# Three wide attentions of an eight-core decoder: value products in 64-column tiles, probability totals added on GpSimd

## The chip, the cores and the metric

The kernel runs on all 8 cores of one Trainium2 chip. The batch has 4 sequences and each of them is given to two cores. The metric is the device time in microseconds of the slowest core, the median over several executions. Engines are named as in the profile: PE is TensorE (PEld its weight loads), DVE is VectorE, ACT is ScalarE, POOL is GpSimd, SP is SyncE.

## What is computed

A decoder of four layers on x (4 x 512 x 128) with a context of 77 rows per sequence. Each layer has a self attention, a cross attention and a feed forward part, in thirteen sublayers in all. Three of the attentions have heads that are 64 wide. Reduced to what matters here they are, for each head h:

```
q = xn @ Wq[:, 64h:64h+64];  k = src @ Wk[...];  v = src @ Wv[...]
p = exp(scale * (q @ k.T) - rowmax)        # keys by queries in the kernel
out_h = (p @ v) / p.sum(over keys)
x = x + concat(out_h) @ Wo
```

- L1_xattn: 16 heads, 512 queries, 512 own keys and 77 context keys (five key tiles, the last with 77 rows)
- L2_xattn: 8 heads, the same keys, the context keys rotated
- L3_attn: 16 heads, causal, and each core computes only its own half of the queries (256), over four key tiles

## The kernel before

The thirteen sublayers run one after the other. Each is one block with a program per engine, so whatever a sublayer loses or gains is added to the whole. The weights of the next sublayer are loaded by SP while the present one computes.

A wide attention (`Attention` with `wide=True`) first normalizes x and transposes it. Then it projects the values of all heads into the SBUF tile `v`. These projections are interleaved with those of the first pair of heads. `plan` then writes out by hand one list of events, and every engine walks through that list in its order and picks out its own part:

- **pair**: q, k and (with context) kc of two heads are projected into one bank (L1281). ACT rounds them into `q_high` and `k_both` and copies them (L1314, L1322, L1324), and DVE subtracts to get the low parts (L1347). They lie in a ring of 6 heads. The kinds of a pair follow each other at consecutive expo events.
- **score**: q by k for one step of tiles (L1480, L1475), in one of two banks. DVE reduces it to the row maxima (L1621, L1612, L1617). PE may write a bank again only when its reduction is done. Scores run two heads ahead of the expo events.
- **guard**: the maxima are transposed on PE (L1499) and DVE copies them as a row into `q_low` (L1635), so that the next product subtracts them.
- **expo**: k by q for one key tile, in one of two banks (L1524 high part, L1526 low part and guard). ACT writes exp of it into one of four tiles of `p` (L1728).
- **value**: `v` by `p` for one head and one step (L1550), two expo events later. Each head has 128 columns in `v`: 64 of values and 64 of ones, which POOL fills once (L1011, L1012; L1015 puts ones into one row of `k_high`). The product so gives 64 rows of output and 64 rows of the sum of p. Heads alternate between two banks, and in an odd head the halves are swapped.
- **lift**: after each head ACT copies 64 rows of sums (L1708) and 64 rows of output (L1710) to SBUF.
- **divide**: for each pair and 128 queries DVE takes the reciprocal of the sums in SBUF (L1653) and multiplies (L1655).

Before the first expo event the ten scores of two heads are computed (four in L3_attn), each with a warming matmul (L550). `probs_free` holds exp n until the value product of exp n-4 is done. DVE computes `ctx_t` at L1827 in the stage's head, and the first projection on PE waits for it.

The thin attentions (8 columns per head) have a plan of their own. Their value products (L1566) are issued for four heads together, each head to its own 32 of the PE's columns and its own 32 rows of the bank.

## Time and profile before

| | |
|---|---|
| median of 3 runs | 1060.83 us (1060.2 to 1061.04) |
| the profiled execution's own time | 1057.69 us |
| its span, slowest core (core 4) | 1055.9 us |
| spans of the 8 cores | 1045.2 to 1055.9 us |
| PE / PEld / DVE / ACT / POOL busy | 922.3 / 562.7 / 624.2 / 508.0 / 39.9 us |
| L1_xattn, in us from the span's start | 315.8 to 528.7 |
| L2_xattn | 735.2 to 852.5 |
| L3_attn | 861.9 to 966.5 |

The span runs from the first to the last instruction of the core. Busy time of PE is modelled at the ends of its matmuls, which overlap each other, so the time that a matmul costs is better read from the start of one to the start of the next. The three stages together are 434.8 us of the span.

### The profile page before, as it was taken

The numbers are of one execution on the slowest core, as the hardware profiler recorded it, in microseconds if no ns is written. First come the engines' busy times: TensorE is split into PE (matmuls) and PEld (weight loads), VectorE is DVE, ScalarE is ACT, GpSimd is POOL, SyncE is SP. The second block draws the span as 40 slices with busy tenths as digits, with TensorE's granted clock in tenths as the row PEclk, the third lists the DMA queues.
The fourth block names the chain that finished last, engine by engine and source line by source line (L and its number), as shares of the span: only waits on it lengthen the run. The fifth ranks groups of instructions, "written<-read, shape, count | busy, mean of one in ns | idle before, by whom it ended". The sixth has DMA issues, their size and how long they took to land. (4 is left out here: it accounts for less than half of the span.)

```text
span 1055.9 us, 13283 instructions; the slowest of 8 cores (1045.2 to 1055.9 us)
## 1 busy us (share of the span) xinstructions
PE 922.3 (87%) x4642; PEld 562.7 (53%) x4669; DVE 624.2 (59%) x1390; ACT 508.0 (48%) x1018; POOL 39.9 (4%) x53
## 2 busy tenths in 40 slices
PE   2999888989988899899978998798789988899988
PEld 1555545644443455456633555486345554677667
DVE  2663573667726566777446763764657554784444
ACT  1466343346644666664422553353466425874432
POOL 3100000000002000000020000000200000001000
PEclk9999897969999899999997999899989998999589
DMA  5000200100000000000010001000000030002100
GB/s 132 1 1 1 84 1 30 66 16 1 1 1 23 1 1 0 1 1 1 1 63 1 1 2 54 1 1 8 1 1 1 1 115 1 1 2 99 71 1 6
DMA packets 3487, 20.87 MB, mean 20 GB/s; under 512 B 657, under 2 KB 1118, under 8 KB 2654
## 3 DMA queue, kind: packets, MB, share of 16 engines
q1 hardware_dynamic: 3422, 20.02, 5.5%
q8 instruction: 39, 0.64, 0.2%
q14 instruction: 26, 0.21, 0.1%
HBM read 19.88 MB, written 0.13 MB: 19 GB/s over the span
## 5 line engine op out<-in xcount | busy, mean ns | idle before, releaser
L1728 ACT ACTIVATE p<-ps 128x512 f32<-128x512 f32 (+5 forms) x212 | 111.6, 533 | 133.0 <-PE ps L1526 97.7
L1621 DVE TENSOR_REDUCE guard_thin<-ps 128x1 f32<-128x512 f32 (+4 forms) x256 | 119.6, 495 | 55.8 <-PE ps L1483 39.9
L1550 PE MATMUL ps<-p,v 128*128 128x512 f32 (+5 forms) x368 | 151.2, 510 | 0.0
L550 PE MATMUL ps<-idle,identity_b 128*128 128x512 bf16 x421 | 128.2, 417 | 14.2 <-PEq L1805 8.2
L1529 PE MATMUL ps<-q_heads,k_parts 128*128 128x512 f32 (+4 forms) x288 | 113.2, 418 | 8.5 <-DVE q_heads L1629 3.1
L1524 PE MATMUL ps<-q_high,k_both 128*128 128x512 f32 (+4 forms) x184 | 110.7, 602 | 2.6 <-DVE q_low L1635 2.4
L1480 PE MATMUL ps<-k_parts,q_heads 128*128 128x512 f32 (+4 forms) x256 | 104.1, 427 | 5.1 <-DVE guard_thin L1621 4.5
L1728 ACT ACTIVATE v<-ps 128x512 f32<-128x512 f32 (+4 forms) x180 | 82.4, 475 | 52.5 <-PE ps L1532 34.8
L1621 DVE TENSOR_REDUCE guard_wide<-ps 128x1 f32<-128x512 f32 (+1 forms) x128 | 81.7, 655 | 21.5 <-PE ps L1480 15.6
L1529 PEld LDWEIGHTS ps<-q_heads,k_parts 128*128 128x128 f32 x288 | 58.1, 204 | 53.8 <-ACT v L1728 32.1
L550 PEld LDWEIGHTS ps<-idle,identity_b 128*128 128x128 bf16 x447 | 45.2, 106 | 63.8 <-issue 36.4
L1480 PE MATMUL ps<-k_both,q_high 128*128 128x512 f32 (+1 forms) x128 | 66.1, 523 | 9.2 <-DVE guard_wide L1621 3.3
L1550 PEld LDWEIGHTS ps<-p,v 128*128 128x128 f32 (+1 forms) x368 | 66.7, 196 | 13.7 <-ACT p L1728 3.4
L1653 DVE RECIPROCAL sums<-sums 128x128 f32<-128x128 f32 x64 | 60.7, 948 | 20.1 <-ACT sums L1708 19.5
L1480 PEld LDWEIGHTS ps<-k_parts,q_heads 128*128 128x128 f32 x256 | 52.7, 207 | 25.2 <-DVE guard_thin L1621 17.6
L1526 PE MATMUL ps<-q_low,k_high 65*128 65x512 f32 (+4 forms) x184 | 66.1, 360 | 0.0
L1566 PE MATMUL ps<-v 128*32 128x512 f32 (+4 forms) x432 | 52.1, 469 | 2.2 <-DVE v L1642 1.6
L1347 DVE TENSOR_TENSOR k_both<-ps,k_both 64x512 fp32r<-64x512 f32 (+1 forms) x56 | 32.2, 575 | 33.1 <-ACT k_both L1314 32.2
L650 ACT ACTIVATE small<-small 128x4 f32<-128x4 f32 (+1 forms) x17 | 3.5, 205 | 99.9 <-DVE small L622 87.1
L1524 PEld LDWEIGHTS ps<-q_high,k_both 128*128 128x128 f32 x184 | 36.4, 198 | 27.1 <-issue 19.0
L1526 PEld LDWEIGHTS ps<-q_low,k_high 65*128 65x128 f32 x184 | 36.1, 196 | 23.7 <-issue 23.7
L1667 DVE RECIPROCAL sums<-ps 128x128 f32<-128x128 f32 x18 | 17.2, 954 | 51.1 <-PE ps L1581 50.9
(337 smaller groups left out, 1564.7 us busy)
## 6 DMA issues: line engine op xcount, KB each, us to landing
gate_up<-in_L_ffn_gate_up SPq DMA_DIRECT2D x1, 2816.0 KB, 15.3
weights_odd<-in_L_ffn SPq DMA_DIRECT2D x1, 2135.0 KB, 10.5
weights_odd<-in_L_attn SPq DMA_DIRECT2D x1, 2113.0 KB, 8.0
weights_odd<-in_L_xattn SPq DMA_DIRECT2D x1, 2050.0 KB, 9.5
weights_odd<-in_L_ffn SPq DMA_DIRECT2D x1, 1540.0 KB, 9.0
weights_odd<-in_L_xattn SPq DMA_DIRECT2D x1, 1359.0 KB, 5.6
weights_even<-in_L_xattn SPq DMA_DIRECT2D x1, 832.5 KB, 4.5
weights_odd<-in_L_attn_g SPq DMA_DIRECT2D x1, 816.5 KB, 4.1
```

Source lines behind the costliest of these rows:

```text
L550: e.matmul(self.ps[:, bank, :], self.identity_b[:, :], self.idle[:, :], start=True, stop=True, skip_group_check=True)
L1347: e.tensor_tensor(low, self.pair_source(kind)[rows, 0:n], high, ALU.subtract).then_inc(s["low"], 1)
L1480: last = e.matmul(bank[:, at:at + m], q[r, qc + qt * 128:qc + qt * 128 + 128], k[r, kc:kc + m], start=True, stop=mask is None, skip_group_ ...
L1524: e.matmul(bank, co.k_both[:, kc:kc + 128], co.q_high[:, qc:qc + m], start=True, stop=False, skip_group_check=True)
L1526: last = e.matmul(bank, co.k_high[0:65, kc:kc + 128], co.q_low[0:65, qc:qc + m], start=False, stop=mask is None, skip_group_check=True)
L1529: last = e.matmul(bank, co.k_parts[:, kc:kc + 128], co.q_heads[:, qc:qc + m], start=True, stop=mask is None, skip_group_check=True)
L1550: last = e.matmul(ps[:, VALUE_BANK + g % 2, first:first + m], co.v[0:keys, self.v_cols(pos, t)], self.probs(n)[0:keys, place], start=opens ...
L1566: last = e.matmul(co.ps[STRIP * i:STRIP * i + STRIP, VALUE_BANK + q // 2, first:first + m], co.v[:, self.v_cols(4 * q + i, t)], self.probs ...
L1621: last = e.tensor_reduce(g[:, qt:qt + 1], bank[:, i * LOCAL:i * LOCAL + m], AX.X, ALU.max, negate=True)
L1653: link(e.reciprocal(sums, sums))
L1667: link(e.reciprocal(sums, moved))
L1728: e.activation(self.probs(n)[0:keys, 0:m], bank, ACT.Exp, scale=self.scale).then_inc(s["probs"], 1)
```

## The change

- The list of events for the wide attentions comes from a new `plan_wide`. Two heads of a pair advance together, the odd one a key tile behind. A value event covers both heads for one step.
- A head has 64 columns in `v`, without ones. A value event issues two products per key tile, one to PE columns and bank rows 0 to 63, the other to 64 to 127, all pairs in one bank.
- POOL adds up the probability tiles of each head into a total (`attend_pool`): per head four additions of 128x512 with five key tiles, and in L3_attn a copy and three additions of parts of 256 columns.
- A new event, total, multiplies both totals of a pair by a 128x64 tile of ones into the second value bank.
- One lift per pair, 128 rows, instead of four of 64 rows; the reciprocal reads the sums from PSUM.
- The guard row is copied by ACT instead of DVE.
- `p` has a ring of 8 tiles instead of 4, and L3_attn a ring of 8 heads instead of 6.
- The kinds of a pair are projected three scores apart (two in L3_attn). Before the first expo only one head's scores and one more are computed, without warming matmuls, and the lead grows to two heads afterwards.
- POOL fills no ones into `v`.

```diff
+WIDE_P, MORE_WIDE_P, TOTALS = 8, 5 * 1024, 7 * 1024
-RING, KEYS = 6, N + 128
+RING, OWN_RING, KEYS = 6, 8, N + 128
...
+        self.ring_heads = OWN_RING if pattern == "own" else RING
-        self.per_group = 1 if wide else 8
+        self.per_group = 2 if wide else 8
-        self.vw = heads * 128 if wide else THIN_V
+        self.vw = heads * 64 if wide else THIN_V
...
+    def plan_wide(self):
+
+        tiles, per_head, kinds = self.step_tiles, len(self.score_steps), self.pair_kinds
+        slots, pairs = [], self.heads // 2
+        for at in range(pairs * len(tiles) + 1):
+            slot = []
+            for odd in range(2):
+                q, i = divmod(at - odd, len(tiles))
+                if 0 <= q < pairs:
+                    slot.append((2 * q + odd, tiles[i]))
+            slots.append(slot)
...
+        gap = 3 if per_head > 2 else 2
+        for pair in range(1, pairs):
+            for k, kind in enumerate(kinds):
+                back = 2 * pair + 1 - self.ring_heads
+                need.append(order.index((back, tiles[-1])) + 1 if back >= 0 else 0)
+                start = 2 * per_head * pair - (len(kinds) - k) * gap
...
+        score(per_head + 1)
+        for slot in slots:
+            for i, (p, t) in enumerate(slot):
+                while guards <= p:
+                    score(done + 1)
+                    guard()
+                ev.append(("expo", p, t))
+                count += 1
+                project()
+                score(per_head + 1 + min(per_head - 1, count) + count * len(scores) // len(order))
+                if i == 0 and len(slot) == 2 or len(slot) == 1:
+                    while waiting:
+                        ev.append(waiting.pop(0))
+                if dividing and dividing[0][0] <= count:
+                    ev.append(dividing.pop(0)[1])
+            for p, t in slot:
+                if p % 2:
+                    waiting.append(("value", p // 2, t))
+                    if t == tiles[-1]:
+                        waiting.append(("lift", p // 2))
+                        dividing.append((count + 5, ("total", p // 2)))
+                        dividing += [(count + 7 + i, ("divide", p // 2, i)) for i in range(self.tiles)]
...
     def probs_free(self, e, n):
...
+        ring = WIDE_P if self.wide else THIN_P
+        if n >= ring:
+            e.wait_ge(self.sub.s["valued"], self.used[self.order[n - ring]])
+            if self.wide:
+                e.wait_ge(self.sub.s["pooled"], self.pooled[self.order[n - ring]])
...
+    def attend_pool(self, e):
+
+        s, count, begun = self.sub.s, 0, {}
+        for pos, tiles, opens in self.totals:
+            numbers = [self.order.index((pos, t)) for t in ([self.step_tiles[0]] if opens else []) + [tiles]]
+            total = self.total(pos)
+            e.wait_ge(s["probs"], max(numbers) + 1)
+            if opens and pos >= 4:
+                e.wait_ge(s["totaled"], pos // 2 - 1)
+            if not opens:
+                e.wait_ge(s["pooled"], begun[pos])
+            if self.pattern == "own":
...
+            else:
+                keys = self.ctx_rows if tiles == ("ctx",) else 128
+                other = self.probs(numbers[0]) if opens else total
+                e.tensor_tensor(total[0:keys, :], other[0:keys, :], self.probs(numbers[-1])[0:keys, :], ALU.add)\
+                    .then_inc(s["pooled"], 1)
+            count += self.total_parts(None)
+            begun[pos] = count
...
-            v = co.v[:, 0:self.ones].rearrange("p (h two c) -> p h two c", two=2, c=128)
-            e.memset(v[:, :, 0, 64:128], 1.0).then_inc(s["filled"], 1)
-            e.memset(v[:, :, 1, 0:64], 1.0).then_inc(s["filled"], 1)
-            e.wait_ge(s["filled"], 2)
             e.memset(co.k_high[64:65, :].bitcast(F32), 1.0).then_inc(s["filled"], 1)
...
+            elif kind == "total":
+                g = step[1]
+                e.wait_ge(s["pooled"], self.pooled[(2 * g + 1, self.step_tiles[-1])])
+                if g:
+                    e.wait_ge(s["finished"], self.tiles * g)
+                for side in range(2):
+                    last = e.matmul(ps[64 * side:64 * side + 64, VALUE_BANK + 1, 0:self.nq], co.ones_wide[:, :],
+                                    self.total(2 * g + side), start=True, stop=True, skip_group_check=True)
+                last.then_inc(s["totaled"], 1)
...
-                    last = e.matmul(ps[:, VALUE_BANK + g % 2, first:first + m], co.v[0:keys, self.v_cols(pos, t)],
-                                    self.probs(n)[0:keys, place], start=opens and t == tiles[0],
-                                    stop=closes and t == tiles[-1], skip_group_check=True)
+                    for side, number in enumerate(numbers):
+                        last = e.matmul(ps[64 * side:64 * side + 64, VALUE_BANK, first:first + m],
+                                        co.v[0:keys, self.v_cols(2 * g + side, t)], self.probs(number)[0:keys, place],
+                                        start=opens and t == tiles[0], stop=closes and t == tiles[-1],
+                                        skip_group_check=True)
                 last.then_inc(s["valued"], 1)
...
-                e.tensor_copy(co.q_low[64:65, qc:qc + self.nq], ps[64:65, TURN_BANK, 0:self.nq]).then_inc(s["guarded"], 1)
...
-                link(e.reciprocal(sums, sums))
+                link(e.reciprocal(sums, ps[:, VALUE_BANK + 1, cols]))
...
+                if self.wide:
+                    qc = self.q_col(u)
+                    e.activation(co.q_low[64:65, qc:qc + self.nq], co.ps[64:65, TURN_BANK, 0:self.nq], ACT.Copy)\
+                        .then_inc(s["guarded"], 1)
+                    continue
...
+                if self.wide:
+                    e.activation(co.o[:, g * N:g * N + self.nq], co.ps[:, VALUE_BANK, 0:self.nq], ACT.Copy)\
+                        .then_inc(s["lifted"], 1)
+                    continue
...
-                e.activation(co.sums[rows, g // 2 % 2, 0:self.nq], bank[other, 0:self.nq], ACT.Copy)\
-                    .then_inc(s["lifted"], 1)
-                e.activation(co.o[rows, g // 2 * N:g // 2 * N + self.nq], bank[rows, 0:self.nq], ACT.Copy)\
-                    .then_inc(s["lifted"], 1)
```

## Rows read from the trace of the kernel before

**Rows 1.** Windows of the three stages: window, its length, busy us (instructions), PEclk, DMA.

```profile
315.80:528.70 212.90, 192.40 (x689) 108.55 (x693) 138.02 (x254) 119.35 (x220) 7.76 (x3) 0.98 0.01 3
735.20:852.50 117.30, 104.79 (x377) 59.50 (x379) 75.53 (x152) 62.07 (x113) 6.91 (x3) 0.96 0.01 2
861.90:966.50 104.60, 91.70 (x543) 68.05 (x545) 68.18 (x139) 64.01 (x140) 0.00 (x0) 0.93 0.03 9
```

**Rows 2.** Timeline of PE in L1_xattn: q projections of two successive pairs.

```profile
395.89 1.02 PE L1281 MATMUL ps<-xt,weights_odd 128*128 128x512 f32 x2
...
418.15 1.02 PE L1281 MATMUL ps<-xt,weights_odd 128*128 128x512 f32 x2
```

**Rows 3.** Timeline of PE in L1_xattn: one full expo, score and value step.

```profile
411.85 0.80 PE L1524 MATMUL ps<-q_high,k_both 128*128 128x512 f32 x1
412.49 0.40 PE L1526 MATMUL ps<-q_low,k_high 65*128 65x512 f32 x1
412.73 0.40 PE L1480 MATMUL ps<-k_both,q_high 128*128 128x512 f32 x1
412.96 1.02 PE L1550 MATMUL ps<-p,v 128*128 128x512 f32 x2
413.42 0.79 PE L1524 MATMUL ps<-q_high,k_both 128*128 128x512 f32 x1
```

**Rows 4.** Timeline of PE in L1_attn (thin): one value product of four heads.

```profile
271.71 0.40 PE L1480 MATMUL ps<-k_parts,q_heads 128*128 128x512 f32 x1
272.04 0.62 PE L1566 MATMUL ps<-p,v 128*32 128x512 f32 x2
...
272.50 0.60 PE L1566 MATMUL ps<-p,v 128*32 128x512 f32 x2
...
273.04 0.50 PE L1529 MATMUL ps<-q_heads,k_parts 128*128 128x512 f32 x1
273.38 0.40 PE L1480 MATMUL ps<-k_parts,q_heads 128*128 128x512 f32 x1
```

**Rows 5.** Groups by line and form, L1_xattn's loop, 335 to 521 us.

```profile
L1621 DVE TENSOR_REDUCE guard_wide<-ps 128x1 f32<-128x512 f32 x64 | 43.0, 688 | 9.2 <-PE ps L1480 8.3
...
L1653 DVE RECIPROCAL sums<-sums 128x128 f32<-128x128 f32 x31 | 29.4, 948 | 9.1 <-ACT sums L1708 8.7
...
L1635 DVE CAST q_low<-ps 1x512 fp32r<-1x512 f32 x16 | 11.0, 689 | 3.2 <-PE ps L1499 2.6
...
L1708 ACT ACTIVATE sums<-ps 64x512 f32<-64x512 f32 x16 | 9.5, 592 | 6.1 <-PE ps L1550 6.0
...
L1655 DVE TENSOR_TENSOR o<-o,sums 128x128 f32<-128x128 f32 x31 | 9.0, 292 | 1.1
```

**Rows 6.** Waits in the same window: total us, times, longest.

```profile
DVE k_both L1347 <- ACT k_both L1314: 16.2, 14, 1.8
...
DVE q_low L1347 <- ACT q_high L1314: 15.6, 7, 2.4
...
PE ps L1281 <- DVE k_both L1347: 5.9, 7, 1.7
...
PE ps L1281 <- DVE q_low L1347: 2.8, 6, 1.2
```

**Rows 7.** Timeline at the head of L1_xattn: DVE and POOL.

```profile
320.68 2.44 DVE L1827 TENSOR_SCALAR ctx_t<-ctx_norm_t,weights_odd 128x77 f32<-128x77 f32 x1
320.82 2.24 POOL L1011 MEMSET v<- 128x2560 f32 x1 [291.30 <-DVE xn L642]
...
325.35 3.30 POOL L1015 MEMSET k_high<- 1x3840 f32 x1
```

**Rows 8.** Timeline of PE in L3_attn.

```profile
916.42 0.43 PE L1499 MATMUL ps<-consts,guard_wide 128*65 128x128 f32 x2 [0.64 <-DVE guard_wide L1621]
...
919.54 0.77 PE L1550 MATMUL ps<-p,v 128*128 128x256 f32 x4
920.14 0.39 PE L1499 MATMUL ps<-consts,guard_wide 128*65 128x128 f32 x2
...
925.52 0.43 PE L1499 MATMUL ps<-consts,guard_wide 128*65 128x128 f32 x2 [0.64 <-DVE guard_wide L1621]
```

More of the change, by code:

```diff
@@ new lines, in plan_wide, with project, score, guard @@
+    def plan_wide(self):
[8 more added lines that the diff above has]
+            slots.append(slot)
+        order = [x for slot in slots for x in slot]
+        scores = [(p, t) for p in range(self.heads) for t in self.score_steps]
+        ready, need = [], []
+        gap = 3 if per_head > 2 else 2
[4 more added lines that the diff above has]
+                start = 2 * per_head * pair - (len(kinds) - k) * gap
+                if pair == 1:
+                    start = 1 + k * (2 * per_head - 1) // len(kinds)
+                ready.append((start, ("pair", kind, pair, len(kinds) * pair + k)))
+        ev, done, guards, count, waiting, dividing = [], 0, 0, 0, [], []
+        def project():
+            while ready and ready[0][0] <= done and need[0] <= count:
+                ev.append(ready.pop(0)[1])
+                need.pop(0)
+        def score(upto):
+            nonlocal done, guards
+            while done < min(upto, len(scores)):
+                project()
+                assert not ready or 2 * per_head * ready[0][1][2] > done
+                ev.append(("score",) + scores[done])
+                done += 1
+                if done > (guards + 1) * per_head or done == len(scores):
+                    guard()
+        def guard():
+            nonlocal guards
+            if guards < self.heads and (guards + 1) * per_head <= done:
+                ev.append(("guard", guards))
+                guards += 1
+        score(per_head + 1)
[3 more added lines that the diff above has]
+                    score(done + 1)
+                    guard()
+                ev.append(("expo", p, t))
+                count += 1
+                project()
+                score(per_head + 1 + min(per_head - 1, count) + count * len(scores) // len(order))
[11 more added lines that the diff above has]
+                        dividing += [(count + 7 + i, ("divide", p // 2, i)) for i in range(self.tiles)]
+        assert not ready and guards == self.heads and done == len(scores)
+        return ev + waiting + [x for _, x in dividing]
@@ new lines, in plan_totals, with total_parts @@
+    def plan_totals(self):
+        self.totals, self.pooled, held = [], {}, {}
+        for pos, t in self.order:
+            first = self.step_tiles[0]
+            if t == first:
+                continue
+            self.totals.append((pos, t, t == self.step_tiles[1]))
+            done = sum(self.total_parts(x) for x in self.totals)
+            self.pooled[(pos, t)] = done
+            if t == self.step_tiles[1]:
+                self.pooled[(pos, first)] = done
+    def total_parts(self, x):
+        return 4 if self.pattern == "own" else 1
@@ L937, in plan @@
             k = e[0]
-            if k in ("pair", "spread", "lift", "divide", "warm", "ka", "move"):
+            if k in ("pair", "spread", "lift", "divide", "total", "warm", "ka", "move"):
                 self.steps.append(e)
@@ L1173, in take @@
             at = self.v_cols(half * 8, t).start
-            dst = co.v[0:m, at:at + 8 * 128].rearrange("p (h two c) -> p h two c", two=4, c=64)[:, :, 0:4:3, :]
-            return copy(dst, bank[0:m, 0:512].rearrange("p (h two c) -> p h two c", two=2, c=64))
+            return copy(co.v[0:m, at:at + 512], bank[0:m, 0:512])
         slot = 4 if t == "ctx" else t
@@ L1294, in pair_room @@
         s = self.sub.s
-        before = 2 * pair + 1 - RING
+        before = 2 * pair + 1 - self.ring_heads
         if before >= 0:
@@ L1538, in attend_tensor @@
                     continue
-                _, pos, tiles, _ = step
-                g = pos // self.per_group
-                e.wait_ge(s["probs"], n + 1)
+                _, g, tiles, _ = step
+                numbers = [self.order.index((2 * g + side, tiles)) for side in range(2)]
+                e.wait_ge(s["probs"], max(numbers) + 1)
                 opens, closes = tiles == self.step_tiles[0], tiles == self.step_tiles[-1]
-                if opens and g >= 2:
-                    e.wait_ge(s["lifted"], 2 * g - 2)
+                if opens and g:
+                    e.wait_ge(s["lifted"], g)
                 for t, place in zip(tiles, self.places(tiles)):
@@ L1623, in attend_vector @@
                     last.then_inc(s["maximum"], 1)
-            elif kind == "guard" and not self.wide:
+            elif kind == "guard" and self.wide:
+                continue
+            elif kind == "guard":
                 u = step[1]
@@ L1732, in output_tensor @@
         co, s, w = self.sub.core, self.sub.s, self.sub.w
-        pairs = self.heads // self.per_group // 2
+        pairs = self.heads // 2 if self.wide else 1
         biased = "bo" in self.sub.at
```

149 lines of the change are left out of this document (46 added, 103 removed).

## The prediction

> **What bounds the kernel now.** I read the windows of the three stages first. They show 434.8 us that the change can touch, with PE at about 0.9 busy and a clock near full [rows 1]. PE's busy time is modelled, so I went to the timeline. In L1_xattn it repeats with the pair of heads: from one q projection to the same one a pair later are 418.15 - 395.89 = 22.26 us [rows 2]. Inside lies a step of expo, score and value of 1.57 us, start to start. The two last intervals before the value product are 0.24 and 0.23 us, one pass of 512 columns. From the value product's start to the next-but-one matmul are 1.57 - 0.24 - 0.23 = 1.10 us, which is the value product and one pass, so the f32 product costs 0.87 us [rows 3]. Ten of them are 8.7 of the 22.26 us.
>
> The rest is not all PE work. The chain of waits shows PE standing before the projections for 8.7 us in seven pairs, 1.2 us per pair [rows 6]. DVE explains it: its busy time in the stage is 138 us, 17.3 per pair with the stage's ends [rows 1], and inside the loop it stands still at the low parts, waiting for ACT's high parts, for 16.2 + 15.6 = 31.8 us, 4.5 per pair [rows 6]. While it stands, the reductions queued behind it don't happen, and PE may not reuse a score bank. So PE work, DVE work and blocked DVE time together make the 22.26 us; no engine is saturated by itself.
>
> **Value products.** There is no 64-column product in the trace. The nearest is the thin one. Four heads' products of 512 columns start at 272.04, their second halves at 272.50, and the next expo at 273.04 [rows 4]: 1.00 us for four heads, where four full-width ones take 3.5. Going in costs 0.33 instead of 0.23 us, coming out 0.34 instead of 0.23. So a two-head step should cost about 1.2 us all told. The ends are that value and no overlap at all, 2 x 0.87 + 0.2 = 1.94 us. I take 1.2, since only the width of the strip differs. Per pair: 10 x 0.87 becomes 5 x 1.2, minus 2.7 us. The total event falls directly behind a value event (count + 5 is an i = 0 slot), so it adds two overlapping products and no new switch, 0.9 us. Net PE work: minus 1.8 us per pair.
>
> In L3_attn, a step of 256 and 64 columns costs 920.14 - 919.54 = 0.60 us [rows 8], four per pair. The new ones are two per pair, each limited by the wider head plus the switch, 0.8 to 0.9 us, plus 0.5 for the total: 2.4 becomes 2.2. That is nothing.
>
> **DVE and ACT.** The guard copies leave DVE: 11.0 us in L1_xattn, 1.4 per pair [rows 5]. ACT takes them at 0.6 each and loses four lifts of 0.59 per pair for one of 0.6 [rows 5], net minus 0.6; it was 119 of 213 us busy [rows 1], so this hides behind PE and DVE. But the guard is now behind ACT's exp. Reciprocals only change their source.
>
> **Stalls.** The projections of a pair are three scores apart instead of one expo, about 5 us. The low parts then finish under other work: I count the 1.2 us of PE stall as gone. DVE still blocks at each of them, and PE offers less cover: per two expo events PE's own work falls from about 3.1 to 2.6 us, while two score buffers remain the only slack. I therefore keep all remaining stalls and add 0.2.
>
> **GpSimd.** The additions are no row of the trace. A memset writes 2560 columns in 2.24 us [rows 7], so 512 written columns take at least 0.45 us; with two read streams and one written in turn, 1.35. I take 1.1. Eight per pair are 9 us beneath 19, hidden by a ring of eight tiles. They decide only above 19.4 / 8 = 2.4 us each, and cost time against before only above 22.26 / 8 = 2.8. The Trainium skill (GPSIMD Engine Reference, section "Elementwise — side-by-side cycle accounting") gives 4497 ns for an addition of 2048 columns; my estimate from it is 1.1 to 1.2 us for 512, and the sum stays the same.
>
> A second effect speaks against the change. L1827 on DVE, 77 columns SBUF to SBUF, lasts 2.44 us and ends with POOL's memset beside it [rows 7]: GpSimd can hold DVE. Four multiplications L1655 and two small minimum operations L1617 per pair read SBUF twice. If each waits half an addition in half of the cases, that is 6 x 0.3 = 1.8 us of DVE per pair; if they aren't held, 0. The Trainium skill (SBUF — State Buffer, section "SBUF: two separate sides") says that such a DVE operation and a GpSimd one that reads SBUF exclude each other for a whole instruction; by it the 1.8 us would apply, and by the memset row alone it stays open. DVE per pair: of the 17.3 us some 1.6 belong to the stage's head and tail (12.5 us of norm, value copies and output in all, my estimate), so 15.7 in the loop, minus 1.4, plus 0 to 1.8, plus up to 4.5 blocked: 18.8 to 20.6. PE: 22.26 - 1.8 - 1.2 + 0.2 = 19.4. I take 19.4, which both allow.
>
> **Ends of the stages.** Before, ten scores and warming products precede the first expo; now six scores: minus 1.5 us each in L1_xattn and L2_xattn. The last pair's tail gets an addition, the total product and loses a lift: plus 1. `ctx_t`: POOL's first memset is now that of `k_high`, 4096 columns at the rate of 3.30 for 3840, 3.5 us; L1827 waits for it instead of for 2.24 us, plus 1.2 in L1_xattn and, with 2048 columns before, plus 1.7 in L2_xattn. PE waits for it.
>
> **Sum.** L1_xattn: 2.9 x 7.5 pairs = 21.5 less, with the ends 20.8 less. L2_xattn: 2.9 x 3.5 = 10, with the ends 8.8 less. L3_attn: one pair is 925.52 - 916.42 = 9.10 us [rows 8]; PE work minus 0.2, the wait for the guard's reduction (0.64) replaced by the wait for ACT's copy, since plan_wide puts an even head's guard directly ahead of its expo; a longer tail: 0, give or take 5. Altogether 29.6 less than the profiled execution's 1057.69 us, 1028.1. The median of the runs is 3.1 above that execution, so 1031 us.
>
> **Rivals.**
> - *PE alone.* The spacing frees DVE and only PE's issue remains, 17.5 us per pair (22.26 - 1.8 - all marked stalls of about 2, and 0.9 hidden in short gaps between matmuls). Then 4.7 x 11 = 52 us, with L3_attn minus 4: 1006 us. For it speaks that DVE's blocked 4.5 us can vanish; against it, that two score banks couple the engines. Chance 0.13.
> - *DVE keeps the rhythm.* It blocks as before and GpSimd holds it: about 21 us per pair, 1.3 x 11 = 14 less, 3 lost at the ends and in L3_attn: 1050 us. Chance 0.16.
> - *GpSimd becomes the bound*, the other side. `probs_free` now also waits for the additions. At 3.1 us each, if each is itself held by DVE's frequent operations, a pair takes 24.8 us: 2.5 x 12 = 30 slower, 1091 us. It decides above 2.8 us per addition. Against it: under 30% of that time is GpSimd work by my estimate. Chance 0.06.
> - *The strips don't overlap* at 64 columns: 1.94 a step and 1.8 for the total, plus 2.8 - 1.2 per pair, 19 and more slower: 1080 us. The thin rows speak against it. Chance 0.03.
> - *No net change*, by losses in L3_attn and at the ends meeting the third case: 0.04.
> - The forecast: 0.58; its own range 1018 to 1043.
>
> Under 0.2% (2 us) this kernel's measurement can't tell a difference; faster is 0.58 + 0.13 + 0.16 = 0.87, same 0.04, slower 0.09. The range of 1007 to 1052 reaches from the first rival to the second.
>
> **What would show it.** The q projections of two successive pairs in L1_xattn should stand 19.4 us apart. A value step of two heads should run 1.2 us including both changes of width, the total 0.9 more. The 8.7 us of PE waiting before L1281 should be nearly gone. GpSimd's additions should be near 1.1 us, and L1655 longer than its 0.29 us where they meet. L1827 should last 3.5 us or more, and L3_attn should stay near 104.6. The prediction fails if the additions exceed 2.4 us, if a value step costs more than 1.5, or if DVE falls behind its two score banks for longer than now.

## The result: 8 per cent slower, and the profile after

The changed kernel takes 1146.01 us (median of 4 runs, 1140.71 to 1150.03) against 1060.93 us: a ratio of 1.079, 95% interval 1.063 to 1.095. In some executions of any of these kernels one die or both run at a lower granted clock and some per cent longer; every ratio leaves them out, medians and ranges hold them, and the changed kernel's profile, where cores 4 to 7 were so, is read on core 0. The prediction was 1031 us and faster. It was wrong in size and in sign, and none of its rivals describes what happened either.

The three stages of the changed kernel on core 0, in the columns of [rows 1]:

```profile
313.70:549.00 235.30, 192.71 (x716) 96.07 (x720) 141.59 (x238) 115.14 (x212) 84.61 (x65) 0.89 0.01 3
757.60:888.00 130.40, 103.61 (x384) 52.57 (x385) 75.49 (x143) 59.30 (x109) 44.06 (x33) 0.88 0.01 2
898.00:1042.00 144.00, 117.27 (x571) 78.70 (x573) 62.41 (x123) 61.94 (x132) 24.72 (x64) 0.73 0.02 7
```

The kernel before, on the same core and cut in the same way, from the first statistics instruction of each block to that of the next:

```profile
316.00:525.90 209.90, 189.15 (x697) 106.82 (x698) 138.64 (x254) 119.60 (x220) 7.77 (x3) 1.00 0.01 3
729.40:846.60 117.20, 104.90 (x379) 59.55 (x380) 75.16 (x151) 62.20 (x113) 6.91 (x3) 0.96 0.01 2
856.00:960.60 104.60, 91.82 (x545) 68.06 (x546) 68.16 (x139) 64.17 (x140) 0.00 (x0) 0.93 0.03 9
```

The three stages take 509.7 us instead of 431.7. They lost 25, 13 and 39 us, 78 of the 80 us by which core 0's span grew (1049.5 to 1129.4). DVE and ACT are about as busy as before, and POOL, now with the additions, 85 of 235 us in L1_xattn. The granted clock (the column behind POOL) is lower in every stage: 0.89, 0.88 and 0.73, where it was 1.00, 0.96 and 0.93.

The timeline of PE in one pair of L1_xattn answers to [rows 2 to 4]:

```profile
423.36 0.62 PE L1564 MATMUL ps<-consts,guard_wide 128*65 128x128 f32 x4 [2.20 <-DVE guard_wide L1683]
...
424.40 1.91 PE L1336 MATMUL ps<-xt,weights_odd 128*128 128x512 f32 x2
...
430.10 0.64 PE L1615 MATMUL ps<-v 128*64 128x512 f32 x1 [0.21 <-ACT p L1790]
...
431.11 0.50 PE L1589 MATMUL ps<-q_high,k_both 128*128 128x512 f32 x1
...
435.77 0.62 PE L1564 MATMUL ps<-consts,guard_wide 128*65 128x128 f32 x4 [1.91 <-DVE max_ctx L1678]
...
437.23 1.03 PE L1516 MATMUL ps<-v,ones_wide 128*64 128x512 f32 x4
...
438.19 0.50 PE L1589 MATMUL ps<-q_high,k_both 128*128 128x512 f32 x1
...
447.30 0.62 PE L1564 MATMUL ps<-consts,guard_wide 128*65 128x128 f32 x4 [2.20 <-DVE guard_wide L1683]
...
448.37 1.05 PE L1336 MATMUL ps<-xt,weights_odd 128*128 128x512 f32 x1
```

What the change promised for PE is there: two heads' value products take 1.01 us (430.10 to 431.11) where one head's took 0.87, and the total 0.96 (437.23 to 438.19). Yet the q projections of two pairs stand 448.37 - 424.40 = 23.97 us apart, not 22.26 [rows 2], still less 19.4. PE stands for 2.20 us and 1.91 us before the transposes of the guard (L1564). After the first of these the projections run at half the clock: two products take 1.91 us (424.40) where they took 1.02 [rows 2]. Half is the lower of the two levels, 1.2 GHz. The waits of PE in the stage, as in [rows 6]:

```profile
PE ps L1564 <- DVE guard_wide L1683: 13.6, 7, 2.2
PE ps L1564 <- DVE max_ctx L1678: 13.2, 7, 2.2
PE ps L1545 <- DVE guard_wide L1687: 4.8, 4, 2.4
```

26.8 us over eight pairs is 3.4 us a pair, new with the change. On core 0 it is more inside the loop, 2.20 + 1.91 = 4.1 us in the pair shown. The waits of [rows 6], before the projections for their low parts, are all but gone. The groups by line of the same stage, as in [rows 5]:

```profile
L1048 POOL TENSOR_TENSOR v<-v 128x512 f32<-128x512 f32 x20 | 25.4, 1271 | 37.0 <-ACT v L1790 36.9
L1718 DVE TENSOR_TENSOR o<-o,sums 128x128 f32<-128x128 f32 x32 | 21.9, 685 | 1.1
```

GpSimd's addition takes 1.27 us. DVE's multiplication of the divide takes 0.685 us on average, where it took 0.292 [rows 5]. The timeline of DVE, and of POOL below it, ahead of the wait at 423.36 shows what PE waits for there:

```profile
417.25 0.69 DVE L1687 TENSOR_REDUCE guard_wide<-ps 128x1 f32<-128x512 f32 x1
417.86 0.95 DVE L1716 RECIPROCAL sums<-ps 128x128 f32<-128x128 f32 x1
418.84 1.11 DVE L1718 TENSOR_TENSOR o<-o,sums 128x128 f32<-128x128 f32 x1
419.87 0.68 DVE L1687 TENSOR_REDUCE guard_wide<-ps 128x1 f32<-128x512 f32 x1
420.47 0.94 DVE L1716 RECIPROCAL sums<-ps 128x128 f32<-128x128 f32 x1
421.45 1.23 DVE L1718 TENSOR_TENSOR o<-o,sums 128x128 f32<-128x128 f32 x1
422.60 0.46 DVE L1678 TENSOR_REDUCE max_ctx<-ps 128x4 f32<-128x308 f32 x1
423.10 0.17 DVE L1683 TENSOR_TENSOR guard_wide<-guard_wide,max_ctx 128x4 f32<-128x4 f32 x1
...
418.53 1.27 POOL L1048 TENSOR_TENSOR v<-v 128x512 f32<-128x512 f32 x1 [0.31 <-ACT v L1790]
421.27 1.26 POOL L1048 TENSOR_TENSOR v<-v 77x512 f32<-77x512 f32 x1 [1.47 <-ACT v L1790]
```

DVE works without a gap. The plan gives it a divide after every exponent, four in a row, and two of them stand ahead of the head's last reduction. A divide is 1.24 us by itself and 2.1 to 2.2 when its multiplication meets an addition: that of 418.84 ends at 419.95, after POOL's ends at 419.80; that of 421.45 ends at 422.68, after POOL's at 422.53. So the head's last reduction starts at 422.60, and PE, which has nothing but the transposes next in its order, waits for it. That the one instruction is held until the other ends is what the Trainium skill (SBUF — State Buffer, section "SBUF: two separate sides") says of a DVE operation with two SBUF inputs against a GpSimd one that reads SBUF; the trace agrees in both places.

The other wait of the pair, 1.91 us at 435.77, has no divide ahead of it. The timeline of DVE:

```profile
433.55 1.41 DVE L1402 TENSOR_TENSOR k_both<-ps,k_both 64x512 fp32r<-64x512 f32 x2 [2.93 <-ACT k_both L1369]
434.99 0.48 DVE L1678 TENSOR_REDUCE max_ctx<-ps 128x4 f32<-128x308 f32 x1
435.50 0.17 DVE L1683 TENSOR_TENSOR guard_wide<-guard_wide,max_ctx 128x4 f32<-128x4 f32 x1
```

The plan puts the projection of k ahead of the head's context scores. So DVE stands for 2.93 us until ACT has rounded k, subtracts for 1.41 us, and only then reduces the scores that the guard needs. In L1_xattn there are two causes, one for each of the pair's two waits.

In L3_attn another wait is new. The timeline of PE and ACT around one of them, to be set beside [rows 8]:

```profile
961.98 0.36 PE L1589 MATMUL ps<-q_high,k_both 128*128 128x256 f32 x1 [2.71 <-ACT q_low L1756]
...
971.49 1.11 PE L1336 MATMUL ps<-xt,weights_odd 128*128 128x512 f32 x2
...
972.71 1.21 ACT L1369 ACTIVATE k_both<-ps 64x512 fp32r<-64x512 f32 x2 [0.59 <-PE ps L1336]
...
973.94 1.28 ACT L1379 ACTIVATE k_high<-k_both 64x512 fp32r<-64x512 f32 x2
...
975.25 0.37 ACT L1756 ACTIVATE q_low<-ps 1x256 fp32r<-1x256 f32 x1
...
975.77 0.36 PE L1589 MATMUL ps<-q_high,k_both 128*128 128x256 f32 x1 [2.71 <-ACT q_low L1756]
```

The plan puts the k projection of a later pair, one score, the guard of an even head and at once that head's exponent behind each other. ACT first rounds and copies the pair's k for 2.5 us, then copies the guard row, and PE has waited 2.71 us. A pair takes 975.77 - 961.98 = 13.79 us, where it took 9.10 [rows 8]. The waits of the stage and one stretch of it by windows:

```profile
PE ps L1589 <- ACT q_low L1756: 18.4, 9, 2.7
```

```profile
985.00:1015.00 30.00, 25.41 (x105) 17.42 (x103) 11.30 (x20) 11.40 (x24) 5.66 (x15) 0.50 0.00 1
```

The waits sum to 18.4 us, but the stage lost 39. For 30 us in a row PE was granted half its clock: it counts as 85% busy there, because each product takes longer, and its waits in that stretch are only 4.6 us in two times. The other cores are like it: their clock in this stage is 0.64 to 0.75, their length 139.6 to 153.3 us. The Trainium skill (TensorE: Matmul & The Clock Gate, section "Part 1: The HAM clock gate (the "warmup" mystery)") says that the throttled state is the default and that activity releases it. By that rule the clock would come back with work, and in these 30 us it did not, though PE was 85% busy.

### The profile page after: what moved, and what is told of

The parts are those of the page before. It is cut to its first block and busy times, and to the rows that moved or that the text cites. A ratio compares the mean times of both kernels' runs of the same rounds, so it can differ in the third digit from the quotient of the medians.

```text
span 1141.8 us, 13577 instructions; the slowest of 8 cores (1127.7 to 1141.8 us)
## 1 busy us (share of the span) xinstructions
PE 978.8 (86%) x4725; PEld 571.1 (50%) x4725; DVE 613.9 (54%) x1350; ACT 500.1 (44%) x998; POOL 179.3 (16%) x210
## 5 line engine op out<-in xcount | busy, mean ns | idle before, releaser
L1790 ACT ACTIVATE v<-ps 128x512 f32<-128x512 f32 (+6 forms) x256 | 124.4, 502 | 123.9 <-PE ps L1597 55.5
L1545 PE MATMUL ps<-k_parts,q_heads 128*128 128x512 f32 (+4 forms) x256 | 106.6, 437 | 4.6 <-DVE guard_thin L1687 4.0
L1589 PE MATMUL ps<-q_high,k_both 128*128 128x512 f32 (+4 forms) x184 | 92.0, 500 | 21.5 <-ACT q_low L1756 21.5
L1790 ACT ACTIVATE p<-ps 128x512 f32<-128x512 f32 (+6 forms) x136 | 69.5, 521 | 88.8 <-PE ps L1591 49.0
L1615 PE MATMUL ps<-p,v 128*64 128x512 f32 (+5 forms) x184 | 97.6, 664 | 1.4 <-ACT v L1790 1.4
L1615 PE MATMUL ps<-v 128*64 128x512 f32 (+5 forms) x184 | 95.8, 651 | 0.4 <-ACT p L1790 0.4
L1545 PE MATMUL ps<-k_both,q_high 128*128 128x512 f32 (+1 forms) x128 | 75.3, 591 | 13.2 <-DVE guard_wide L1687 9.9
L1591 PE MATMUL ps<-q_low,k_high 65*128 65x512 f32 (+4 forms) x184 | 78.4, 426 | 0.0
L1716 DVE RECIPROCAL sums<-ps 128x128 f32<-128x128 f32 x64 | 60.7, 949 | 32.2 <-PE ps L1516 32.2
L1048 POOL TENSOR_TENSOR v<-v 128x512 f32<-128x512 f32 (+1 forms) x44 | 55.8, 1278 | 71.7 <-ACT v L1790 71.3
L1545 PEld LDWEIGHTS ps<-k_parts,q_heads 128*128 128x128 f32 x256 | 54.8, 215 | 23.6 <-DVE guard_thin L1687 16.4
L1048 POOL TENSOR_TENSOR v<-v,p 128x512 f32<-128x512 f32 (+1 forms) x38 | 48.2, 1277 | 69.7 <-ACT p L1790 69.7
```

Source lines behind the costliest of these rows:

```text
L1048: e.tensor_tensor(total[0:keys, :], other[0:keys, :], self.probs(numbers[-1])[0:keys, :], ALU.add)\
L1545: last = e.matmul(bank[:, at:at + m], q[r, qc + qt * 128:qc + qt * 128 + 128], k[r, kc:kc + m], start=True, stop=mask is None, skip_group_ ...
L1589: e.matmul(bank, co.k_both[:, kc:kc + 128], co.q_high[:, qc:qc + m], start=True, stop=False, skip_group_check=True)
L1591: last = e.matmul(bank, co.k_high[0:65, kc:kc + 128], co.q_low[0:65, qc:qc + m], start=False, stop=mask is None, skip_group_check=True)
L1615: last = e.matmul(ps[64 * side:64 * side + 64, VALUE_BANK, first:first + m], co.v[0:keys, self.v_cols(2 * g + side, t)], self.probs(number ...
L1716: link(e.reciprocal(sums, ps[:, VALUE_BANK + 1, cols]))
```

## The experiments

The kernel before ran beside every experiment, and each ratio is against its own runs there. For three experiments there is none, and only medians and stage lengths are told. Stage lengths are those of one core of the profiled execution, cut as above; it is often the fastest of the eight. Where the other cores differ by more than a few us, their lengths are given too.

### Is it the place of the guard's copy?

```diff
 # VectorE
-            elif kind == "guard" and self.wide:
-                continue
+            elif kind == "guard" and self.wide:
+                ...
+                e.wait_ge(s["guard_turned"], u + 1)
+                e.tensor_copy(co.q_low[64:65, ...], ps[64:65, TURN_BANK, ...]).then_inc(s["guarded"], 1)
```

ACT passes over the wide guards in return.

> The changed kernel with one edit undone: the guard row is copied by DVE again, as before. Theory P (the place of the guard in the new list): in L3_attn the even head's guard follows the k projection of a pair and stands directly ahead of its own expo. Both ACT and DVE work on that projection at that moment, so moving the copy to DVE changes little: L3_attn stays above 135 us, the whole within 15 us of 1146. Theory E (the engine: ACT is the wrong queue for the copy): the 2.7 us that PE stands before each even head's expo in L3_attn go away, L3_attn comes to 110 us or less and the whole to 1115 or less.

Measured: 1160.49 us (1146.01 to 1182.27, 4 runs). Stages 235.2, 130.6 and 152.9 us. In L3_attn the same 2.7 us wait stands before the same exponent, 18.7 us in nine waits, now for DVE's copy. The engine that copies is not the cause: the place right behind the projection's low and high parts is bad on either.

The other way round, the kernel before with its wide guard copied by ACT, and DVE passing over it:

```diff
 # ScalarE, kernel before
-            elif step[0] == "guard" and not self.wide:
+            elif step[0] == "guard":
+                if self.wide: e.activation(co.q_low[64:65, ...], co.ps[64:65, TURN_BANK, ...], ACT.Copy)...
```

> The kernel before with one part of the change alone: the guard row copied by ACT instead of DVE, with the old list of events. Theory P: the old list has a value product and more between a guard and its expo, so the time stays within 10 us of 1061. Theory E: ACT's copies come late here too, and the kernel is slower by 20 us or more.

Measured: 1066.19 us, ratio 1.0087 (1.0051 to 1.0124). Stages 211.4, 115.3 and 101.9 us. The copy on ACT costs about 1 per cent in the old order of events (1.24 at most by the interval). In the profiled execution the kernel's time is set by two cores of 1066 us, whose L3_attn takes 111.6 and 112.3 us with the clock at 0.80 and 0.78. On the six others it is 100.5 to 101.9 us at 0.95 and more, and their spans are 1041 to 1051 us. There the excess lies in the last stage's clock; why these two cores fell into it, no run shows.

### Do scores further ahead remove the waits?

```diff
-                score(per_head + 1 + min(per_head - 1, count) + count * len(scores) // len(order))
+                score(per_head + 1 + min(per_head - 1 + (2 if per_head > 2 else 2), count) + count * len(scores) // len(order))
```

> The changed kernel with scores two further ahead of the expo events (12 instead of 10 with five key tiles, 6 instead of 4 in L3_attn), so that each guard comes two expo events earlier; nothing else. Theory P: the waits before the guard's transposes in L1_xattn (3.4 us per pair) fall by at least half and those before the even heads' expo in L3_attn disappear; L3_attn comes to 110 us or less, L1_xattn to 215 or less, the whole to about 1085. Theory G (DVE is overloaded because GpSimd locks it): the lead doesn't matter, the waits stay and the whole is above 1130.

Measured: 1103.63 us, ratio 1.0432 (1.0367 to 1.0497). L3_attn falls from 144.0 to 109.5 us, nearly the old length: this was the guard directly ahead of its exponent. Two of the eight cores, the slowest, still have 122.5 us there, with the clock at 0.76 instead of 0.89. L1_xattn goes only from 235.3 to 227.8 (224.4 to 228.4 over the cores), against 215 expected. Of the two waits before the transposes one is left per pair, and it has grown to 2.8 us; the period stays at 24.0 us. There the lead alone does not cure it.

### What is the clock's share?

```diff
 # TensorE, L1_xattn and L2_xattn: before the guard's transposes; L3_attn: before an even head's exponents
+                    e.wait_ge(s["guarded"], n * self.guards)
+                    co.keep_warm(e, 8, TURN_BANK)
...
+                if self.wide and self.pattern == "own" and pos % 2 == 0 and tiles == self.step_tiles[0] and n:
+                    co.keep_warm(e, 8, EXPO_BANK + n % 2)
```

> The changed kernel with eight warming products of 512 columns (1.7 us at the full clock) where PE now stands: before the guard's transposes in L1_xattn and L2_xattn, before the even heads' first expo in L3_attn. Theory C (most of the loss is the clock, halved after PE's waits): the clock returns to 0.95 and more and the whole falls by 30 us or more, to 1115 or less, though no wait is removed. Theory W (most of the loss is the waits themselves): the clock returns but the time moves by less than 15 us either way.

Measured: 1111.07 us, ratio 1.0408 (1.0329 to 1.0488). Eight products that nothing needs, put where PE stood, take 3.8 per cent off (ratio 1.079 to 1.041): 35 us between the medians, 32 us between the spans of core 0 (1129.4 to 1097.3). The first and the last stage by windows:

```profile
315.73:540.90 225.17, 199.42 (x828) 100.14 (x840) 140.90 (x238) 115.09 (x212) 84.67 (x65) 0.98 0.01 3
...
887.69:1009.13 121.44, 101.58 (x621) 65.21 (x630) 61.49 (x124) 61.57 (x132) 25.03 (x64) 0.95 0.02 8
```

The clock goes from 0.89 to 0.98 and from 0.73 to 0.95, and the stages lose 10 and 23 us though PE does more. With PE kept at work in its waits the same order of events has the clock back, which agrees with the rule cited above. So on core 0 some 33 of the 78 us lost in the stages are the slow clock behind the waits, as a lower bound, since the added products take time too. The rest is not divided further here; L3_attn, for one, is still 17 us longer than before (121.4 against 104.6), about what its waits come to (18.4 us).

### Is it GpSimd's hold on DVE?

```diff
 # VectorE: the reciprocal goes back to PSUM, so the multiplication reads one operand from SBUF
-                sums = co.sums[:, pair % 2, cols]
+                sums = ps[:, VALUE_BANK + 1, cols]
```

> The changed kernel with one edit: the reciprocal is written back into the PSUM bank of the totals instead of SBUF, so that the multiplication of the divide event reads SBUF only once. Theory G (GpSimd's additions hold DVE operations with two SBUF inputs, which makes DVE late and PE wait): the multiplication takes 0.29 us again instead of 0.53 in the mean, and the whole falls by 15 us or more. Theory P (the place of the guards and projections in the list): the multiplication gets short, the whole moves by less than 10 us, since L3_attn hardly has that contention.

> The kernel with scores two further ahead, and with the reciprocal in PSUM as well. With the guards earlier, DVE's lateness is what is left before the guards' transposes in L1_xattn (2.8 us once per pair). Theory G: 12 us or more below the 1104 of the lead alone, L1_xattn at 218 or less. Theory P: within 6 us of it, as the burst of divides beside two projections is the cause and not the hold.

Measured: the edit alone 1164.56 us (1134.1 to 1187.73, 4 runs), with the lead 1116.99 us (1104.26 to 1139.38). The multiplication's group by line in the edit alone shows that the hold is gone from it:

```profile
L1718 DVE TENSOR_TENSOR o<-o,ps 128x128 f32<-128x128 f32 x60 | 17.3, 288 | 2.1
```

Stages of the edit alone 224.2, 129.9 and 140.6 us: some 10 us less than the changed kernel in L1_xattn (224 to 229 over the cores, where it had 229 to 240), next to nothing in the other two. The hold is real, but the late reductions stay: both waits before L1564 are still there, at 1.86 and 1.91 us.

With the lead it is worth more. L1_xattn takes 206.5 to 213.2 us over the cores instead of 224.4 to 228.4 with the lead alone, and the one wait left falls from 2.78 to 1.74 us. Expected, if the hold matters, was 218 or less. The medians don't show it: in L2_xattn the cores have 125 to 132 us (with the lead alone 127 to 131), in L3_attn 110 to 128, and the slowest core ran at a clock of 0.855. In x2_lead part of the 2.78 us is the hold on another instruction: the small minimum L1683, which also reads two operands from SBUF and stands right before the transposes, takes 1.26 us at 429.05, where it takes 0.17 by itself.

### Is it the burst of divides?

```diff
-                        dividing += [(count + 7 + i, ("divide", p // 2, i)) for i in range(self.tiles)]
+                        dividing += [(count + 7 + 2 * i, ("divide", p // 2, i)) for i in range(self.tiles)]
```

Together with the lead and the reciprocal in PSUM:

> As the run before it, and the divides of a pair two expo events apart instead of one. Theory B (DVE's work of a pair comes in one burst of 11 us and then it stands 4 us): the waits of PE fall by another 1 to 2 us per pair, L1_xattn to 210 or less and the whole to 1075 or less. If DVE's work in sum is what counts, nothing changes (within 4 us).

Measured: 1069.34 us, ratio 1.0034 (0.9955 to 1.0113); stages 206.9, 119.7 and 103.8 us. Over the cores L1_xattn is 206.8 to 212.8 us, no shorter than with lead and reciprocal, though its wait is 2.44 us again; what the spacing adds is in L2_xattn (119.7 to 121.2) and L3_attn (103.8 to 104.8). With six warming products ahead of the transposes in L1_xattn and L2_xattn as well:

> As the run before it, with six warming products ahead of each guard's transposes in L1_xattn and L2_xattn, to see what the clock still costs. Theory C: the clock in these stages returns from 0.89 to 0.97 or more and the whole falls by 10 us more, towards 1065. If the waits are gone by then, the warming products only add: 24 x 1.3 us at most, 15 to 30 us slower than the run before it.

Measured: 1082.61 us, ratio 1.0166 (1.0021 to 1.031). The two intervals overlap. In the stages the warming costs more than it returns: L2_xattn 125.4 us on every core instead of 119.7 to 121.2, with the clock at 0.93 as without it. The same without the reciprocal in PSUM:

> The kernel of y3 without the reciprocal in PSUM: scores two further ahead and divides two expos apart, the product o times reciprocal again reading two operands from SBUF. Theory G (VectorE's operations on two SBUF operands are held by GpSimd's additions, 0.51 us a product instead of 0.29, and that hold is on the path): 64 products at 0.2 us more are 14 us of VectorE, about half of it on the path, ratio 1.008 to 1.02 against 1.003 for y3. Theory S (what mattered in y3 was the spacing of the divides, which lets the scores' reductions through in time): the ratio is within 0.005 of y3's, 0.998 to 1.008.

Measured: 1063.79 us, ratio 1.0065 (1.0033 to 1.0096). The multiplication's group by line here:

```profile
L1718 DVE TENSOR_TENSOR o<-o,sums 128x128 f32<-128x128 f32 x64 | 24.2, 379 | 2.2
```

Spaced divides meet the additions less often (0.379 us against 0.506 with the lead alone), and with the hold or without it the ratio is the same within its interval. From the lead alone (1.0432) the spacing takes 3.7 per cent off (1.0065). In L1_xattn, spacing and the reciprocal in PSUM do the same work: either one brings it from 224 to 228 us down to 205 to 213, both together no further. Both shorten the burst that a reduction has to sit out. And the spacing alone, on the changed kernel:

> The changed kernel with one edit: a pair's divides stand two exponents apart in the plan instead of one, in all three wide attentions. Theory S (a burst of four divides, 1.5 us each on VectorE, holds up the reductions of the scores by up to 4 us, and spreading them is most of the cure): the ratio falls from 1.079 to 1.04 to 1.055, with L1_xattn at 218 to 226 us. Theory B (spacing helps only where the scores already run ahead, since in the changed kernel the guard stands right behind its head's last score and waits for VectorE whatever is queued elsewhere): the ratio stays at 1.06 or above and L1_xattn above 228 us. In L3_attn, where two heads have one guard and the divides take every second exponent of eight, either theory leaves 2.5 us per pair before the exponent (L1756), 135 us or more for the stage.

Measured: 1116.06 us, ratio 1.0546 (1.0508 to 1.0584). L1_xattn 211.5 us (211.5 to 214.8 over the cores), L2_xattn 125.0 (to 128.3), L3_attn 136.2, but 145.1 to 151.8 on the seven other cores. Waits of PE in its first and last stage, on the core with 136.2:

```profile
PE ps L1564 <- DVE max_ctx L1678: 12.7, 7, 2.4
...
PE ps L1589 <- ACT q_low L1756: 14.9, 7, 2.7
```

So the two edits work in different stages. Spacing gives back some 20 us in L1_xattn and nothing in L3_attn, where the changed kernel's cores had 139.6 to 153.3 us; the lead gives 8 in L1_xattn and, on six of eight cores, 30 and more in L3_attn. In L1_xattn spacing removes the wait that had divides ahead of it: 2.6 us in two waits are left of 13.6 in seven. The other one, behind k's low part, stays: 12.7 us, as it was 13.2. No run moves the projection of k away from the context scores, so whether that alone would have removed it is open.

### The wait that was left

With lead, reciprocal and spacing PE still stands once per pair, as the timeline of y3_lead_recip_spaced shows:

```profile
403.06 0.62 PE L1564 MATMUL ps<-consts,guard_wide 128*65 128x128 f32 x4 [2.44 <-DVE max_ctx L1678]
403.62 0.64 PE L1615 MATMUL ps<-p,v 128*64 128x512 f32 x1
...
422.78 1.08 PE L1564 MATMUL ps<-consts,guard_wide 128*65 128x128 f32 x4 [2.44 <-DVE max_ctx L1678]
423.80 1.12 PE L1615 MATMUL ps<-v 128*64 128x512 f32 x1
```

The same wait of 2.44 us is followed by full clock in one pair (value product 0.64) and by half in another (1.12). The edit puts the guard one score later, which nothing needs so early:

```diff
-                if done > (guards + 1) * per_head or done == len(scores):
+                if done > (guards + 1) * per_head + (1 if per_head > 2 else 0) or done == len(scores):
```

> The kernel of y3 (scores two further ahead, the reciprocal written back to PSUM, the divides two expos apart), and in the two stages of five tiles a head the guard's transposes stand one score step later in the plan; L3_attn is as in y3. In y3's profile TensorE waits 2.44 us once per pair before L1564, for the reduction of the context scores (L1678), which stands on VectorE behind a divide and the two low parts of the pair's k. Theory D (the wait is one of place: TensorE comes to the transposes before VectorE's queue has come to the last reduction, and nothing but these transposes needs it so early): the waits before L1564 sum to under 6 us in L1_xattn instead of 17.4, its period goes from 21.1 to 18.6 to 19.5 us per pair, L1_xattn takes 188 to 196 us instead of 207 and L2_xattn 108 to 114 instead of 120, and the whole kernel 1040 to 1052 us on this chip's scale, a ratio of 0.97 to 0.99: faster than the kernel before. Theory F (VectorE's own chain sets the rhythm; the wait comes back before another instruction, a score or the exponent's copy): the period stays at 20.5 to 21.2 us and the ratio at 0.995 to 1.01.

Measured: 1048.91 us, ratio 0.9832 (0.9766 to 0.9899): faster than both kernels, by 1.0 to 2.3 per cent against the one before. Its stages, two successive q projections, and its waits in L1_xattn:

```profile
313.17:507.52 194.35, 174.90 (x719) 91.97 (x720) 129.45 (x239) 113.60 (x212) 84.44 (x65) 0.95 0.01 4
711.75:828.83 117.08, 97.80 (x385) 50.68 (x386) 72.33 (x143) 59.44 (x109) 43.97 (x33) 0.91 0.01 2
838.21:941.36 103.15, 89.32 (x574) 58.96 (x575) 61.15 (x124) 60.27 (x132) 24.91 (x64) 0.95 0.03 9
```

```profile
395.61 1.02 PE L1336 MATMUL ps<-xt,weights_odd 128*128 128x512 f32 x2
...
413.47 1.02 PE L1336 MATMUL ps<-xt,weights_odd 128*128 128x512 f32 x2
```

```profile
PE ps L1545 <- DVE max_ctx L1678: 5.4, 7, 1.5
...
PE ps L1564 <- DVE max_ctx L1678: 1.3, 2, 1.0
```

The period is 413.47 - 395.61 = 17.86 us, 4.4 less than before the change; with lead, reciprocal and spacing it was 422.78 - 403.06 = 19.72 us in the pair shown above. What PE still waits for a bank of scores is 0.7 us a pair. L2_xattn stays at its old 117.1 us, with the clock at 0.91, where 108 to 114 was expected. These stages are of the fastest core, 1028.7 us. The slowest two, 1046 us, have about the same L1_xattn and L2_xattn, but 114 us in L3_attn with the clock at 0.78; this edit leaves that stage alone. Two scores later:

> As z1_guard_late, with the guard's transposes two score steps later instead of one in the two stages of five tiles. Theory D: what z1 leaves of the wait goes too, within 5 us of z1 or up to 8 us better; if the wait was covered already, z1 and z2 are equal. If instead the exponents of the head then come behind the guard's copy on ScalarE, TensorE waits before L1589 for the q_low row (L1756), 1 to 2 us once per head, and z2 is 10 to 25 us slower than z1.

Measured: 1054.14 us, ratio 0.9938 (0.9909 to 0.9967); L1_xattn 197 to 201 us over the cores, where one score later has 191 to 195. Now PE waits 6.7 us in seven waits for the guard row (L1756) before the exponent. One score is the better place. And the late guard alone on the changed kernel:

> The changed kernel with one edit: in the two stages of five tiles the guard's transposes stand one score step later. Nothing else is moved, so the divides still come one after another and L3_attn keeps its wait of 2.7 us per pair. Theory D: most of the 3.4 us per pair before L1564 goes, and with it some of the halved clock: L1_xattn 235 to 215 to 222 us, L2_xattn 130 to 120 to 124, the whole 1146 to 1110 to 1128 us, ratio 1.05 to 1.065. Theory F (VectorE's chain is late by more than one step, so the wait is only shortened where the plan has slack, or comes back at the exponent): L1_xattn stays above 228 us and the ratio above 1.07.

Measured: 1123.37 us, ratio 1.063 (1.0564 to 1.0696). The ratio is inside what was expected if most of the wait goes, but L1_xattn, at 225.6 us, lies between the two expectations: the waits before L1564 are down from 26.8 to 2.0 us, while those before the next scores (L1545) are up from 4.8 to 18.3. While the divides come in a burst, a later guard mostly moves the wait.

## Why the prediction was wrong

**Right.** The value step (1.01 us plus a slower step behind it, 0.34 instead of 0.23 us from 431.11 to 431.45, and one ahead of it, 0.33 us from 412.79 to 413.12 in y3_lead_recip_spaced, against 1.2 predicted with both changes of width) and the total (0.96 against 0.9). The PE waits before the projections are all but gone. GpSimd's additions (1.27 us against 1.1) are inside the bounds of 0.45 to 1.35 and bound nothing. The hold on DVE is there and of the feared size: four multiplications at 0.685 instead of 0.292 are 1.6 us per pair, against 0 to 1.8. POOL's memset of `k_high` lasts 3.52 us, and L1891, the old L1827, 3.73. These rows are from the head of L1_xattn, as in [rows 7]:

```profile
318.06 3.73 DVE L1891 TENSOR_SCALAR ctx_t<-ctx_norm_t,weights_odd 128x77 f32<-128x77 f32 x1
318.20 3.52 POOL L1071 MEMSET k_high<- 1x4096 f32 x1 [290.86 <-DVE xn L644]
```

**First failed step: "I therefore keep all remaining stalls and add 0.2".** DVE's and PE's work per pair were added up as if they could slide past each other, and only the old stalls were looked for. The new plan makes new ones, both before the guard's transposes (L1564), which stand right behind the last score of their head and need its reduction at once. In one head of a pair two divides, lengthened by GpSimd's hold, stand on DVE ahead of that reduction: 2.20 us. In the other it is k's low part, for which DVE stands 2.93 us until ACT is done: 1.91 us. So the 0.2 was 4.1 us per pair, and with the slower clock the period became 23.97 instead of 19.4. The prediction had both pieces: that DVE blocks at the low parts while PE offers less cover, and, as a sign of being wrong, that DVE falls behind its two score banks; it counted up to 4.5 us of blocking on DVE, but no wait of PE behind it beyond the 0.2. This was to be read from the diff: `dividing += [(count + 7 + i, ...)]`, the place of the pair's kinds, and the condition in `score`. That it is this shows in w1_spaced_alone, where spacing removes the first wait and leaves the second; in the step from x2_lead to z3_without_recip, where the spacing takes 3.7 per cent off; and in z1_guard_late, where, with lead, spacing and the reciprocal in PSUM, moving the transposes by one score brings the period to 17.86 us. The same PE work then runs at the "PE alone" rival's 17.5 us per pair, nearly.

**Second failed step: in L3_attn "the wait for the guard's reduction (0.64) replaced by the wait for ACT's copy ...: 0, give or take 5".** The prediction named the wait and the place, even that the even head's guard stands directly ahead of its exponent, but gave it no length. It did not list what is queued before it on ACT: the pair's k, 1.21 and 1.28 us. The wait is 2.71 us, the pair 13.79 instead of 9.10 us and the stage 39 us longer. "So this hides behind PE and DVE" is the same miss: the copy's own 0.59 us hides, its place does not, on either engine (x1_guard_dve).

**Third: the clock.** No term of the sum held it: PE's work was priced as in a stage at 0.93 to 1.00. The granted clock fell to half behind many of the new waits. x3_warm gives at least 33 of the 78 us lost in the stages to it.

**The other side's rival** had GpSimd as the bound above 2.8 us per addition. The additions took 1.27. *DVE keeps the rhythm* came nearest in kind, with DVE blocked as before and held, but it gave 21 us per pair and a gain. The loss came at other places, and the chance of 0.09 for slower was far too low for a list of events that was rewritten.

## What to carry to other kernels

When a hand-written order is replaced, walk the new list for each engine and write beside every instruction that others wait for what is queued ahead of it in time; a total per engine hides a wait of 2 us that comes once or twice per pair. Work with no hurry (here the divides) is spread over the period and not issued in a burst ahead of urgent work, and a product that needs a late result is moved back by one step. A wait on TensorE can cost more than its own length, since the work behind it may run at half clock: here, in L3_attn, 18.4 us of waits went with 39 us of loss.

## What was not expected of the hardware

- The granted clock stayed at 0.50 for 30 us in L3_attn with PE 85% busy and two waits of at most 2.3 us in it. In another kernel, the same wait of 2.44 us was followed by full clock once and by half clock another time (y3_lead_recip_spaced).
- Unneeded products in the waits made a kernel 3.8 per cent faster, and one with fewer waits slower in the stages that had them (L2_xattn 125.4 instead of 119.7 to 121.2 us).
- A DVE multiplication of 128x128 went from 0.29 to up to 1.23 us beside a GpSimd addition, and stayed at 0.288 once one operand came from PSUM. The tiny minimum L1683 (128x4) went from 0.17 to 1.26 us in the same way.
